# Normalised tiles transposed and evicted on ScalarE inside the tail of the pass before

## The edit

All 32 transposed tiles of `s_xn` and of `s_z` are now evicted by ScalarE. For passes 1 to 3 the transposes and evictions of a tile of `s_xn` stand directly after `emit_ln12` of that tile, in the tail of the pass before.

```diff
-    def transpose_to_at(src_buf_ap, rbufs_of_tile, tag, scale_col=None, bias_col=None,
-                        evac_engine="scalar"):
-        for tt in range(NTQ):
+    def transpose_tile_to_at(tt, src_buf_ap, rbufs, tag, scale_col=None, bias_col=None):
+        if True:
             for kc in range(8):
...
                 if scale_col is not None:
-                    if evac_engine == "scalar":
...
-                    else:
-                        S.add("vector", lambda v, kc=kc, dst=dst, psl=psl: v.tensor_scalar(
-                            dst, psl, scale_col[:, kc:kc + 1], bias_col[:, kc:kc + 1],
-                            Alu.mult, Alu.add),
...
+                    S.add("scalar", lambda sc, kc=kc, dst=dst, psl=psl: sc.activation(
+                        dst, psl, Act.Identity,
+                        bias=bias_col[:, kc:kc + 1], scale=scale_col[:, kc:kc + 1]),
...
+                else:
                     S.add("scalar", lambda sc, dst=dst, psl=psl: sc.copy(dst, psl),
...
-        transpose_to_at(s_xn, lambda tt: [Bxn[tt]], "q%d_xnT" % q, scale_col=s_gA,
-                        bias_col=s_bA, evac_engine="vector")
+        if q == 0 or not pipelined:
+            transpose_to_at(s_xn, lambda tt: [Bxn[tt]], "q%d_xnT" % q,
+                            scale_col=s_gA, bias_col=s_bA)
         if q == 0:
             emit_presplit()
...
-        transpose_to_at(s_z, lambda tt: [Bz[tt]], "q%d_xfT" % q, evac_engine="vector")
+        transpose_to_at(s_z, lambda tt: [Bz[tt]], "q%d_xfT" % q)
...
             if pipelined and q + 1 < NQ:
                 emit_ln12(q + 1, t, s_big[:, t * 1024:(t + 1) * 1024],
                           [Bbig[2 * t], Bbig[2 * t + 1]])
+                transpose_tile_to_at(t, s_xn, [Bxn[t]], "q%d_xnT" % (q + 1),
+                                     scale_col=s_gA, bias_col=s_bA)
```

More of the change, by code:

```diff
@@ L548, in transpose_to_at @@
                     IDENT),
-                    reads=[*rbufs_of_tile(tt), Bsetup], writes=[Bp[bank]],
+                    reads=[*rbufs, Bsetup], writes=[Bp[bank]],
                     tag=tag + "_tp%d_%d" % (kc, tt))
@@ L553, in transpose_to_at @@
                 if scale_col is not None:
-                    if evac_engine == "scalar":
[L555 to L559, removed]
-                    else:
-                        S.add("vector", lambda v, kc=kc, dst=dst, psl=psl: v.tensor_scalar(
-                            dst, psl, scale_col[:, kc:kc + 1], bias_col[:, kc:kc + 1],
-                            Alu.mult, Alu.add),
-                            reads=[Bp[bank], Bsetup], writes=[Bat[kc][tt]],
-                            tag=tag + "_ev%d_%d" % (kc, tt))
-                elif evac_engine == "scalar":
+                    S.add("scalar", lambda sc, kc=kc, dst=dst, psl=psl: sc.activation(
+                        dst, psl, Act.Identity,
+                        bias=bias_col[:, kc:kc + 1], scale=scale_col[:, kc:kc + 1]),
+                        reads=[Bp[bank], Bsetup], writes=[Bat[kc][tt]],
+                        tag=tag + "_ev%d_%d" % (kc, tt))
+                else:
                     S.add("scalar", lambda sc, dst=dst, psl=psl: sc.copy(dst, psl),
@@ L569, in transpose_to_at @@
                           tag=tag + "_ev%d_%d" % (kc, tt))
[L570 to L573, removed]
+    def transpose_to_at(src_buf_ap, rbufs_of_tile, tag, scale_col=None, bias_col=None):
+        for tt in range(NTQ):
+            transpose_tile_to_at(tt, src_buf_ap, rbufs_of_tile(tt), tag,
+                                 scale_col=scale_col, bias_col=bias_col)
     def conv_steps(q, cj, src_ap, src_bufs, carry_buf, carry_ap, gate_ap_fn, gate_bufs,
```

## What the kernel has to compute

```python
def block(x):                       # x: (8, 2048, 1024), float32
    x = x + layernorm(attn(layernorm(x)))
    return x + layernorm(ffn(layernorm(x)))

def attn(x):                        # Hyena-like, order 2
    xn = layernorm(x) * gamma + beta
    v, g0, g1 = split(xn @ W_in + b_in)        # 1024 -> 3 x 1024
    y = causal_conv128(v, k0) * g0
    y = causal_conv128(y, k1) * g1
    return x + (y @ W_out + b_out)

def ffn(x):
    s = sigmoid(x @ enc_W + enc_b)             # 1024 -> 2048
    c = s @ s2c_W + s2c_b                      # 2048 -> 64
    gates = top-2 of 8 softmax(tanh(c @ rW1 + rb1) @ rW2 + rb2), renormalised
    o = sum_e gates_e * (relu(c @ We1_e + be1_e) @ We2_e + be2_e)
    d = sigmoid(sigmoid(o @ c2s_W + c2s_b) @ dec_W + dec_b)
    return layernorm(d) * ln_g + ln_b
```

## Where the time went without the edit

| | us |
|---|---|
| median of 2 timed runs | 3954.7 (3940.93 to 3968.47) |
| profiled execution, its own time | 3978.17 |
| profiled execution, span of the slowest core | 3976.6 |
| span of the other cores | 3927.5 to 3972.5 |
| TensorE matmuls busy | 3247.5 (82%) |
| VectorE busy | 979.7 (25%) |
| ScalarE busy | 723.6 (18%) |
| GpSimd busy | 301.6 (8%) |
| chain that ended last | PE 70%, ACT 8%, DMA 6%, DVE 5% |

### Profiler output for the unedited kernel

One profiled execution on the slowest core, in us unless ns is written; L12 is line 12 of the kernel. 1 busy time (PEld: TensorE's weight loads), 2 busy tenths in 40 slices (PEclk: granted clock), 3 DMA queues, 4 the chain that ended last, 5 costly groups with the idle time before them and its releaser, 6 DMA issues.

```text
span 3976.6 us, 39563 instructions; the slowest of 8 cores (3927.5 to 3976.6 us)
## 1 busy us (share of the span) xinstructions
PE 3247.5 (82%) x14240; PEld 1878.3 (47%) x14240; DVE 979.7 (25%) x1832; ACT 723.6 (18%) x1281; POOL 301.6 (8%) x255
## 2 busy tenths in 40 slices
PE   0799997979759997977949999797985999798893
PEld 0597354323359646322429845432335964642241
DVE  0202432041020352024021154204103035202401
ACT  0200002063130001136040000206213000213502
POOL 1240000010030000000020000001003000000002
PEclk9897898998969998998969999899887999898896
DMA  2251001221222101121213200122022210112121
GB/s 64 59 144 53 0 21 44 66 60 34 74 63 84 30 0 42 56 60 38 64 56 90 72 0 18 47 64 62 32 74 63 84 30 0 42 56 60 38 64 39
DMA packets 241245, 203.79 MB, mean 51 GB/s; under 512 B 45496, under 2 KB 192968, under 8 KB 241056
## 3 DMA queue, kind: packets, MB, share of 16 engines
q1 hardware_dynamic: 231552, 174.10, 14.8%
q0 software_dynamic: 9504, 27.18, 2.7%
HBM read 186.02 MB, written 14.68 MB: 50 GB/s over the span
## 4 chain that ended last, share of the span: by engine, by line
PE 70%; ACT 8%; DMA 6%; DVE 5%; issue 4%; ACTq 2%; POOL 2%; POOLq 2%; DVEq 1%; SPq 0%
PE pb L689 14%; PE pb L1052 11%; PE pb L807 11%; PE pb L756 6%; PE pb L596 3%; PE pb L598 3%; PE pb L599 3%; PE pb L597 3%; PE pb L1032 3%; PE pb L632 2%; DVE s_hl L905 2%; DMA s_big<-L_ffn_We 2%; POOLq L133 2%; PE pb L633 2%; PE pb L634 2%
## 5 line engine op out<-in xcount | busy, mean ns | idle before, releaser
L689 PE MATMUL pb<-s_wb,s_at 128*128 128x128 f32 x6144 | 704.2, 279 | 14.8 <-DVE s_big L710 13.0
L689 PEld LDWEIGHTS pb<-s_wb,s_at 128*128 128x128 f32 x6144 | 703.4, 196 | 15.8 <-issue 15.7
L1052 PE MATMUL pb<-s_big,s_wb 128*128 128x512 f32 x1024 | 454.6, 606 | 20.9 <-ACT s_xn L1062 12.5
L807 PE MATMUL pb<-s_at,s_wb 128*128 128x512 f32 x1024 | 450.7, 596 | 4.4 <-DMA s_wb<-L_ffn_enc_W 3.8
L1052 PEld LDWEIGHTS pb<-s_big,s_wb 128*128 128x128 f32 x1024 | 196.9, 194 | 281.6 <-issue 280.7
L807 PEld LDWEIGHTS pb<-s_at,s_wb 128*128 128x128 f32 x1024 | 189.6, 190 | 262.1 <-issue 261.3
L567 ACT COPY s_at<-pb 128x128 f32<-128x128 f32 x128 | 25.8, 270 | 1347.6 <-PE pb L545 1342.2
L905 DVE TENSOR_TENSOR s_hl<-s_wtmp,s_hh 128x512 bf16<-128x512 f32 x256 | 176.9, 692 | 225.1 <-ACT s_hh L902 188.0
L756 PE MATMUL pb<-s_wb,s_at 128*128 128x128 f32 x2048 | 229.6, 275 | 0.1
L756 PEld LDWEIGHTS pb<-s_wb,s_at 128*128 128x128 f32 x2048 | 229.0, 192 | 0.6 <-issue 0.4
L899 ACT ACTIVATE s_wtmp<-pb,s_be 128x512 f32<-128x512 f32 x256 | 175.4, 685 | 137.1 <-PE pb L890 113.7
(11 more groups left out here) (194 smaller groups left out, 3191.3 us busy)
## 6 DMA issues: line engine op xcount, KB each, us to landing
s_wb<-L_attn_W_in SPq DMA_DIRECT2D x96, 512.0 KB, 3.9
s_wb<-L_ffn_enc_W SPq DMA_DIRECT2D x128, 256.0 KB, 2.8
s_wb<-L_ffn_dec_W SPq DMA_DIRECT2D x128, 256.0 KB, 2.6
s_wb<-L_attn_W_out SPq DMA_DIRECT2D x32, 512.0 KB, 4.1
s_we1h<-we1hd SPq DMA_DIRECT2D x32, 256.0 KB, 2.6
s_we1l<-we1ld POOLq DMA_DIRECT2D x32, 256.0 KB, 2.9
y<-s_x SPq DMA_DIRECT2D x16, 512.0 KB, 2.6
s_bias<-L_attn_b_in SPq DMA_DIRECT2D x96, 64.0 KB, 3.5
```

What stands on the lines that cost most here:

```text
L689: last = t.matmul(pb[bank][:, tt * 128:(tt + 1) * 128], s_at[:, kc * 512 + tt * 128: kc * 512 + (tt + 1) * 128], wap[:, kc * 128:(kc + 1) ...
L807: last = t.matmul(pb[mi][:, :], eap[:, mi * 128:(mi + 1) * 128], s_at[:, kc * 512:(kc + 1) * 512], start=(kc == 0), stop=(kc == 7))
L1052: last = t.matmul(pb[mi][:, :], dap[:, mi * 128:(mi + 1) * 128], s_big[:, kc * 512:(kc + 1) * 512], start=(kc == 0), stop=(kc == 15))
```

## Timing with the edit

New time over old: 1.0097, so slower.

The change makes the kernel slower by 1%: the ratio to the kernel before is 1.0097, with a 95% interval of 1.0062 to 1.0133, so 25 to 53 us and 38 us in the middle; from the 3954.7 us of the kernel before, that makes about 3993 us, where 3978 us were forecast. The profiled execution took 4019.92 us, its slowest core 4018.4 us, the others 3960.0 to 4012.4 us.

A forecast was written before the change was run, and what follows sets the result against it. The LayerNorm chain through ScalarE, VectorE and GpSimd was taken to set the weight load's time between passes, presplit's chain the first pass; +10 us tails, +6 us `s_z` and +8 us first pass gave +24 us, 3978 us, range 3945 to 4010.

The forecast's parts named there:

- all three places: Tail boundaries +10 us for three, `s_z` evictions +6 us over four passes, first pass +8 us; sum +24 us, 0.6%.
- Taking the transposes off the head of a pass gives nothing: Between passes: first W_in matmul waits for its weights' DMA, starting 1.57 us after the last transpose, so no gain.
- The size of the tail: Tail, ScalarE in the LayerNorm chain: 0.5 to 1.1 us left over per tile, about 3 us per boundary, +10 us for three.
- the case for a loss over 2%: Boundaries: TensorE longer at half clock, evictions 0.4 us; twice each loss plus 10 us per boundary, about 4035 us; chance 0.05.
- The range of 2.2 to 2.9 us for the hold: Tail, per tile: eight evictions at 0.21 to 0.3 us plus about 0.5 us of start, against a 1.76 us ScalarE gap.
- The first pass: 32 ScalarE evictions before presplit's first cast delay it 7 to 9 us; the delay comes through in full, +8 us.
- The evictions of `s_z`: VectorE starts them 1.9 us before ScalarE's last normalisation ends; about +1.5 us, four times, +6 us.
- The clock, the way to a loss over 2%: Each boundary: longer pauses bring TensorE back at half clock for longer, 10 us per boundary; slower by over 2%, chance 0.05.

## Review

### Why the prediction was right, and where its sizes were not

It forecast a small loss of 24 us, 0.6%, from ScalarE being given work in three places where the end of a stage hangs on it; measured were 0.97% (0.62% to 1.33%) and, by stages, 34 us. The direction and all three places were right; two of the three sizes were too small.

**The main cause.** In the tail of a pass ScalarE is part of the chain that sets when the next pass can start: for each tile a LayerNorm, two GpSimd operations, and a second LayerNorm, then residual, store and the load of the weights of W_in. The eight evictions of a tile now stand between ScalarE's normalisation and that second LayerNorm. They hold it for 3.44 us where, at most tiles, it had 1.76 us to wait anyway. Each of three tails grew from about 72.7 to 78.2 us, 17 of the 34 us; with that move alone in the kernel, the tails grew by 16.4 us and no other stage that was measured by more than 0.7 us. The excess of the hold over the free gap, summed over the twelve tiles, accounts for it in each variant: 16.3 us for 16.6 measured in the change, 7.1 for 7.0 with plain copies, and 35.3 for 34.9 with VectorE evicting.

**Taking the transposes off the head of a pass gives nothing: right.** It was argued that the first W_in matmul waits for its weights, not for the transposes that ended 1.57 us earlier. Afterwards the same matmul waits 11.31 us for the same DMA, and it starts 4.8 us after the issue of its load, in the median of all cores, as before. The margin was thinner than the row chosen made it look: 0.1 us in the median over all cores and boundaries. So the load and the transposes ended almost together, and the argument held because the load came no earlier than they did.

**The size of the tail: too small.** The term that was too small is the price of an eviction: 0.21 us was taken from evictions by plain copy, with up to 0.3 us for a slow TensorE, and 3 us per boundary came out of it. A price of 0.4 us for evictions with scale and bias was named, but only in the case for a loss over 2%, and not in the sum. An eviction with gamma and beta took 2.90 us for eight, 0.36 us each, and each boundary lost about 5.5 us. With plain copies in their place the eight took 1.85 us and a boundary lost 2.3 us. The range of 2.2 to 2.9 us for the hold was right for the copies; the kernel does not use copies there. The Trainium skill, on its page "ScalarE: Activation LUTs", section "What ACT_TABLE_LOAD costs", gives 186 ns plus 0.833 ns per column for an activation with immediate operands, 93 ns more for each pointer operand, and an overlap of 93 ns back to back. For 128 columns and two pointers that makes an estimate of 386 ns each in a row; the trace agrees roughly, with 0.36 us. The page gives no figure for a plain copy, but it prices the pointers that a plain copy does not have.

**The first pass: right in kind, too small in the main for the same reason.** ScalarE has to do 32 evictions before the first cast of presplit (the splitting of the expert weights into two bf16 halves, through columns of `s_big` that W_in needs at its end), and presplit's chain ends late enough to hold up the last third of W_in. Forecast were 7 to 9 us. The 32 evictions take 11.2 us, the cast starts 10.9 us after the last normalisation, and the stage grew by 11.8 us (by 10.2 us with the tail left as it was). Of the 11.8 us, 11.0 us are the later cast; presplit's own length, which scatters, and the end of the stage make up the rest. That the cast is what matters, and not the W_in matmuls starting 4.4 us later, was shown by 32 idle activations in front of the cast, all evictions left on VectorE: W_in started on time, and the stage still grew by 9.4 us. The 4.4 us themselves are taken up by the wait of 13.0 us or more that TensorE had there on every core before.

**The evictions of `s_z`: right.** Forecast +1.5 us per pass, measured +1.3 to +1.7 us. ScalarE starts its copies only when its last normalisation is done, where VectorE had started 1.9 us before that point, and goes at about the same pace (0.22 against 0.24 us each). These are plain copies, so the price from the profile fitted.

**The clock, the way to a loss over 2%: not taken.** It was said that longer pauses could also bring TensorE back at half clock for longer, 10 us at each boundary. TensorE is now idle for 11 us before W_in, but it was at half clock through the tail already in the kernel before. Granted clock (the column after POOL) of 20 us from the first W_in matmul of pass 1 and of a part of the tail ahead of it, first of the kernel before, then of the kernel after:

```profile
1103.00:1133.00 30.00, 0.00 (x0) 0.00 (x0) 11.30 (x29) 21.96 (x38) 18.93 (x9) 0.50 0.13 53
1148.00:1168.00 20.00, 19.60 (x154) 19.63 (x155) 1.38 (x2) 0.00 (x0) 0.00 (x0) 0.86 0.24 69
```

```profile
1115.00:1145.00 30.00, 5.99 (x20) 3.61 (x20) 10.52 (x26) 24.11 (x48) 16.14 (x7) 0.50 0.09 36
1172.00:1192.00 20.00, 19.86 (x152) 19.89 (x153) 1.38 (x2) 0.00 (x0) 0.00 (x0) 0.84 0.26 73
```

In the tail it is 0.50 in both, the lower of the two levels, 1.2 GHz. In the 20 us from the first W_in matmul, it is 0.84 against 0.86, 0.4 us of work. The W_in stages of passes 1 to 3 grew by 0.3 to 0.7 us each.

**What stays open.** The stages sum to 34 us and the ratio says 38 us with an interval from 25 to 53 us; whether anything is left between the two can't be told from these runs. Why presplit took 2.5 us longer in the mean here than before was not settled; it did so by 1.5 us with an unchanged first pass as well. Nor was it tried whether the store of the output in front of the weight load, rather than the LayerNorm chain, could be moved.

### What to carry to other kernels

Before moving work into an idle engine's gap, look where the gap lies in the engine's own order and what waits behind it: VectorE, 25% busy and idle 3.7 us per tile in this tail, was the worse choice (+35 us), because the work became ready just when its gap ended, and what the critical chain needed next stood behind it. Before removing work in front of a wait, read which wait ends last, and on more than one row: here it was a DMA, by 0.1 us in the median, and 10 us of transposes per boundary were free. And price an eviction by rows of its own form (here 0.36 us with per-partition scale and bias, 0.23 us as a copy), since small operations in a chain are paid in full.

### What was not expected of the hardware

An eviction of 128x128 from PSUM with scale and bias read per partition cost ScalarE 0.36 us in a row of eight and 0.35 us in a row of 32 (11.23 us), against 0.23 us for a plain copy in a row of eight (1.85 us); VectorE's, with the same two operands, took 0.33 us in a row of eight (2.64 us). TensorE ran at a granted clock of 0.50 in all three rows of eight and still kept up with the copies, so it is not what sets the two longer times. So for this form ScalarE is not the faster engine, while for plain copies it is about even (0.22 us each against VectorE's 7.58/32 = 0.24 us).
